# A graph layer on one core: first-order key sums per head in one PSUM bank, query rows scaled on ScalarE

**Profiler page.** The page is one execution under the profiler, slowest core; times in us unless marked ns, Lnnn a source line. Parts: engine busy times, 40 slices in busy tenths (PEclk is TensorE's granted clock), DMA queues, the critical chain, the costliest instruction groups (busy, mean ns, idle before and its releaser), DMA issues.

```text
span 2669.9 us, 43343 instructions
## 1 busy us (share of the span) xinstructions
PE 2028.6 (76%) x11987; PEld 1327.7 (50%) x12035; DVE 1525.0 (57%) x3840; ACT 1116.9 (42%) x3117; POOL 1413.7 (53%) x1315
## 2 busy tenths in 40 slices
PE   4656767788888887877878888888764699999940
PEld 3434543455555543443434434444554588888840
DVE  6888887788888884433333434443443333333348
ACT  3635541333333333443444544444343244444433
POOL 1263443677776774555656665665265355533333
PEclk8768888799999998888888988998755799999975
DMA  7300000233323232222323332337564455555574
GB/s 273 124 30 24 27 28 23 77 85 90 88 87 90 85 87 62 87 85 78 89 87 94 90 94 86 93 97 82 126 202 135 104 94 95 95 95 94 95 182 158
DMA packets 163353, 254.66 MB, mean 95 GB/s; under 512 B 27025, under 2 KB 123667, under 8 KB 163188
## 3 DMA queue, kind: packets, MB, share of 16 engines
q0 software_dynamic: 66864, 150.75, 23.6%
q1 hardware_dynamic: 93364, 99.37, 12.4%
q10 hardware_dynamic: 2960, 2.57, 0.3%
HBM read 188.61 MB, written 63.98 MB: 95 GB/s over the span
## 4 chain that ended last, share of the span: by engine, by line
PE 43%; DVE 6%; another core or an unknown queue 5%; issue 5%; ACT 2%; DMA 1%; SPq 1%; DVEq 0%; POOL 0%; POOLq 0%; ACTq 0%
PE b L1793 10%; PE bqk L2055 8%; PE bank L2035 8%; PE bank L1910 5%; PE bqk L1921 3%; PE b L1805 2%; PE bank L1995 1%; PE b L2025 1%; DVE st L1115 1%; PE bqk L1957 1%; PE bqk L1928 1%; PE bqk L1929 1%; DVE acc L1352 1%; PE bqk L1950 1%
## 5 line engine op out<-in xcount | busy, mean ns | idle before, releaser
L767 POOL DMA_INDIRECT big<-xn_dram,big x880 | 902.0, 1025 | 523.2 <-issue 216.2
L1793 PE MATMUL b<-big 128*128 128x256 f32 x1760 | 500.9, 413 | 42.3 <-DVE acc L1352 20.5
L1793 PEld LDWEIGHTS b<-big 128*128 128x128 f32 x1760 | 328.4, 202 | 269.0 <-issue 129.4
L1352 DVE TENSOR_TENSOR acc<-acc,b 128x256 f32 x440 | 182.9, 416 | 424.5 <-PE b L1793 208.9
L907 ACT ACTIVATE big<-big 128x128 f32<-128x128 f32 x880 | 280.0, 394 | 118.3 <-PE b L1793 61.9
L796 POOL DMA_INDIRECT sum_dram<-mid,idxy x113 | 175.3, 1551 | 279.6 <-ACT mid L1022 214.9
L2055 PE MATMUL bqk<-big,mid 128*128 x896 | 223.1, 392 | 27.6 <-issue 26.2
L2035 PEld LDWEIGHTS bank<-late,mid 128*128 128x128 f32 x1808 | 222.6, 194 | 5.9
L2035 PE MATMUL bank<-late,mid 128*128 128x128 f32 x1808 | 222.9, 277 | 0.0
L962 ACT ACTIVATE big<-bank 128x512 f32<-128x512 f32 (+1 forms) x208 | 106.5, 577 | 276.4 <-remote 166.7
L2055 PEld LDWEIGHTS bqk<-big,mid 128*128 128x128 f32 x896 | 162.1, 191 | 66.3 <-issue 47.9
(11 more groups left out here) (331 smaller groups left out, 3486.0 us busy)
## 6 DMA issues: line engine op xcount, KB each, us to landing
big<-w SPq DMA_DIRECT2D x32, 512.0 KB
mid<-z_dram SPq DMA_DIRECT2D x114, 130.0 KB, 2.1
mid<-b SPq DMA_DIRECT2D x113, 128.0 KB
big<-xn_dram,big POOLq DMA_INDIRECT x880
sum_dram<-mid SPq DMA_DIRECT2D x19, 640.0 KB, 13.5
big<-sum_dram SPq DMA_DIRECT2D x18, 640.0 KB, 9.6
acc<-x_pad SPq DMA_DIRECT2D x10, 640.0 KB, 6.1
xn_dram<-big SPq DMA_DIRECT2D x9, 640.0 KB
```

The source lines that it names most:

```text
L767: pool.indirect_dma_start(out=gx[t % GB], out_offset=None, in_=xn_dram, in_offset=bass.IndirectOffsetOnAxis(ap=dstA[:, t:t + 1], axis=0)). ...
L1352: v.tensor_tensor(mine, mine, ps_pair[p % 2][:, 0:C], ALU.add).then_inc(s_add, 1)
L1793: a = pe.matmul(ps_pair[p % 2][:, 0:C], wd[t % (2 * EB)], gx[t % GB], start=(j == 0), stop=(j == 1))
```

**Starting point.**

- median of 3 runs: 2666.37 us (2664.69 to 2680.48)
- profiled execution: time, span: 2671.67 us, 2669.9 us
- busy: TensorE, VectorE, ScalarE, GpSimd: 2028.6, 1525.0, 1116.9, 1413.7 us
- mean granted clock of TensorE, share of full: 0.862
- 740 to 880 us (key turns): TensorE, VectorE, ScalarE, GpSimd busy: 118.33, 120.15, 52.31, 101.16 us of 140; clock 0.98
- 460 to 600 us (key turns): the same: 111.24, 112.59, 45.34, 91.56 us of 140; clock 0.88
- first-order matmuls, 470 to 1,000 us (L1824, L1826): mean 380 ns and 274 ns, 168 records of each
- last key products end, first query transposes start: 1011.3 us, 1028.97 us

**Computes.**

```python
qkv = (x @ Wqkv.T + bqkv).reshape(B, N, 3, H, D)      # H = 8 heads, D = 32
qn = _normalize(q * scale) * (scale * temperature)
kn = _normalize(k) * scale
vN = v1 / N                                           # v1 = a column of ones, then v
kv_mod = einsum('bhni,bhnj,bhne->bhije', kn, kn, vN)  # second order
kv = einsum('bhnd,bhne->bhde', kn, vN)                # first order
vsum = sum(vN, axis=-2)
y = 0.5 * einsum('bhni,bhnj,bhije->bhne', qn, qn, kv_mod) + scale**2 * einsum('bhnd,bhde->bhne', qn, kv) + scale**4 * vsum
y = y[..., 1:] / y[..., :1]
out = y.reshape(B, N, H * D) @ Wproj.T + bproj
```

**Change tried.** The first-order sums are now taken head by head: eight matmuls of 64 stationary columns (the head's values and keys) by 65 moving ones (keys, a one, squared keys), heads in pairs one above the other in bank 2, in the place of four matmuls with 128 stationary columns over banks 2 and 3. Values, keys, the one and the squares of a head lie side by side in `vk`. The query rows are scaled by ScalarE with one activation per head (L1413 is gone from VectorE). In the finish the head blocks are brought to their places by 32 small matmuls, and VectorE spreads them over the heads.

```diff
@@ -52,6 +52,8 @@
 LW = DUMMY + NBK * CAP
 BIG = 16384
 DW = 48
+VK = 3 * D + 1
+LG = 2 * D + 1
 NK = NBK
 QB = 4
 NQB = (NK + QB - 1) // QB
@@ -216,14 +218,12 @@
         nrm = part([P, 2 * H])
         rn = part([P, 2 * H])
         kd = [part([P, H, DW]) for _ in range(2)]
-        KX = 1 + 2 * P
-        kx = [part([P, 2, KX]) for _ in range(2)]
-        vb = [part([P, C]) for _ in range(2)]
+        vk = [part([P, H, VK]) for _ in range(2)]
         kk0 = part([P, H, 16, D])
         over = used[0]
         used[0] = either
         fin = [part([P, 512]) for _ in range(2)]
-        ling = [part([P, 386]) for _ in range(2)]
+        ling = part([P, 772])[:, 0:H // 2 * LG]
         selT = part([P, 4, P])
         m2T = [part([P, 4, P]) for _ in range(2)]
         m16 = [part([P, P]) for _ in range(2)]
@@ -404,6 +404,7 @@
         ps_rec = [(b6, b7)[k][:, 0:P] for k in range(2)]
         ps_bp = bank[2][:, 0:C]
         ps_Y = bqk[:, 0:512]
+        ps_mom = [bqk[:, P * a:P * (a + 1)] for a in range(2)]
         ps_X = bqk[:, 512:1024]
         ps_zT = [b6[:, 0:C], b7[:, 0:C]]
         ps_lg = [bank[0][:, 0:U * X], bank[3][:, 0:U * X]]
@@ -917,7 +918,7 @@
                 act.wait_ge(s_bias, s + 2)
                 if s >= 2:
                     act.wait_ge(s_acc, s - 1)
-                act.activation(vb[k], bqk[:, 2 * C:3 * C], ACT.Copy).then_inc(s_vb, 1)
+                act.activation(vk[k][:, :, 0:D], bqk[:, 2 * C:3 * C].rearrange("p (h d) -> p h d", h=H), ACT.Copy).then_inc(s_vb, 1)
                 act.activation(sq, qkvb, ACT.Square).then_inc(s_sq, 1)
                 answer(NORM_ASKS + s, nrm, ss, ACT.Sqrt)
                 if s < NK - 1:
@@ -925,11 +926,14 @@
                 if s >= SKIP:
                     offsets(2 * (s - SKIP) + 3)
                 act.wait_ge(s_kd, s + 1)
-                kh = kd[k][:, :, 0:D].rearrange("p (a h) d -> p a h d", a=2)
-                act.activation(kx[k][:, :, 1:1 + P].rearrange("p a (h d) -> p a h d", h=4), kh, ACT.Copy)
-                act.activation(kx[k][:, :, 1 + P:KX].rearrange("p a (h d) -> p a h d", h=4), kh, ACT.Square).then_inc(s_kx, 1)
+                act.activation(vk[k][:, :, D:2 * D], kd[k][:, :, 0:D], ACT.Copy)
+                act.activation(vk[k][:, :, 2 * D + 1:VK], kd[k][:, :, 0:D], ACT.Square).then_inc(s_kx, 1)
+                for h in range(H):
+                    mine = slice(D * h, D * (h + 1))
+                    act.activation(rows[:, s, mine], qkvb[:, mine], ACT.Copy, scale=rn[:, h:h + 1]).then_inc(s_qr, 1)
 
             act.wait_ge(s_pz, 16)
+            act.wait_ge(s_xnst, 16 * NU)
             evac_xT(0, 0)
             for s in range(NK):
                 if s == SKIP:
@@ -1329,10 +1333,6 @@
                     link(v.tensor_scalar(rpk[:, 1, :], rpk[:, 0, :], 127, None, ALU.bitwise_and))
                     v.tensor_copy(locA[:, cols], rpk[:, 1, :]).then_inc(s_recs, 1)
 
-            def qrow(t):
-
-                return flat(rows[:, ds(t, 1), :])
-
             def weights(q):
 
                 if 4 * q < 2 * EP:
@@ -1384,6 +1384,7 @@
                 if s:
                     v.wait_ge(s_kk, s)
                     v.wait_ge(s_sq, s)
+                    v.wait_ge(s_qr, H * s)
                 v.tensor_tensor(qkvb, bqk[:, 0:2 * C], bqkv_b, ALU.add).then_inc(s_bias, 1)
                 if s >= SKIP:
                     weights(e // 2 + 2)
@@ -1399,19 +1400,13 @@
                 link(v.tensor_tensor(rn, rn, fac, ALU.mult))
                 if s == NK - 1:
                     link(v.tensor_scalar(rn[:, H:2 * H], rn[:, H:2 * H], vmask, None, ALU.mult))
-                qh = qkvb[:, 0:C].rearrange("p (h d) -> p h d", h=H)
                 kh = qkvb[:, C:2 * C].rearrange("p (h d) -> p h d", h=H)
-                rq = rn[:, 0:H].unsqueeze(2)
                 rk_ = rn[:, H:2 * H].unsqueeze(2)
                 if s >= 2:
                     v.wait_ge(s_acc, s - 1)
                     v.wait_ge(s_kx, s - 1)
                 mark(v.tensor_tensor(kd[k][:, :, 0:D], kh, rk_.broadcast_to([P, H, D]), ALU.mult))
                 mark(v.tensor_tensor(kd[k][:, :, D:DW], kh[:, :, 0:16], rk_.broadcast_to([P, H, 16]), ALU.mult))
-                if s == 0:
-                    v.wait_ge(s_xnst, 16 * NU)
-                v.tensor_tensor(qrow(s).rearrange("p (h d) -> p h d", h=H), qh, rq.broadcast_to([P, H, D]), ALU.mult
-                                ).then_inc(s_qr, 1)
                 join()
                 v.sem_inc(s_kd, 1)
                 for h in range(3):
@@ -1427,29 +1422,32 @@
             def finish_moments():
 
                 v.wait_ge(s_acc, NK)
+                v.wait_ge(s_qr, H * NK)
                 for a in range(2):
                     mark(v.tensor_scalar(fin[a], bank[a][:], 0.5, None, ALU.mult))
-                    mark(v.tensor_copy(ling[a], bank[2 + a][:, 0:386]))
+                mark(v.tensor_copy(ling, bank[2][:, 0:H // 2 * LG]))
                 join()
                 for a in range(2):
                     mark(v.tensor_scalar(fin[a][:, 480:512], fin[a][:, 480:512], 0.5, None, ALU.mult))
                 join()
                 v.sem_inc(s_fin, 1)
-                for a in range(2):
-                    at = ling[a]
-                    mark(v.scalar_tensor_tensor(out=gram[a], in0=at[:, KX + 1:KX + 1 + P], scalar=0.5, in1=blk, op0=ALU.mult, op1=ALU.mult))
-                    mark(v.tensor_scalar(gvec[a], at[:, KX:KX + 1], SCALE ** 2, None, ALU.mult))
-                    mark(v.tensor_scalar(cvec[a], at[:, 0:1], SCALE ** 4, None, ALU.mult))
                 v.wait_ge(s_finT, 1)
                 for a in range(2):
                     mark(v.tensor_copy(m2T[a].rearrange("p g f -> p (g f)"), bank[a][:]))
                 mark(v.tensor_copy(selT.rearrange("p g f -> p (g f)"), bank[3][:]))
                 join()
                 v.sem_inc(s_m2T, 1)
+                heads = [P, 4, D]
+                blk4 = blk.rearrange("p (j d) -> p j d", j=4)
                 for a in range(2):
-                    mark(v.scalar_tensor_tensor(out=linT[a], in0=bank[2][:, P * a:P * (a + 1)], scalar=SCALE ** 2, in1=blk,
+                    wide = [ps_mom[a][:, 33 * m:33 * m + D].unsqueeze(1).broadcast_to(heads) for m in range(3)]
+                    mark(v.scalar_tensor_tensor(out=gram[a].rearrange("p (j d) -> p j d", j=4), in0=wide[0], scalar=0.5, in1=blk4,
                                                 op0=ALU.mult, op1=ALU.mult))
-                    mark(v.tensor_scalar(m16[a], bank[2][:, 2 * P + P * a:2 * P + P * (a + 1)], 0.5, None, ALU.mult))
+                    mark(v.tensor_scalar(gvec[a], ps_mom[a][:, D:D + 1], SCALE ** 2, None, ALU.mult))
+                    mark(v.scalar_tensor_tensor(out=linT[a].rearrange("p (j d) -> p j d", j=4), in0=wide[1], scalar=SCALE ** 2, in1=blk4,
+                                                op0=ALU.mult, op1=ALU.mult))
+                    mark(v.tensor_scalar(m16[a].rearrange("p (j d) -> p j d", j=4), wide[2], 0.5, None, ALU.mult))
+                    mark(v.tensor_scalar(cvec[a], ps_mom[a][:, 99:100], SCALE ** 4, None, ALU.mult))
                 v.wait_ge(s_corr, 1)
                 join()
                 for a in range(2):
@@ -1596,7 +1594,7 @@
             v.wait_ge(s_zz, 16 * (NU + 2))
             v.wait_ge(s_accb, NU)
             for k in range(2):
-                link(v.memset(kx[k][:, :, 0:1], 1.0))
+                link(v.memset(vk[k][:, :, 2 * D:2 * D + 1], 1.0))
             for s in range(SKIP):
                 key_turn(s)
             unpack()
@@ -1816,15 +1814,14 @@
                 if part_ < 2:
                     for j in range(4):
                         h = 4 * part_ + j
-                        pe.matmul(bank[part_][D * j:D * (j + 1), :], vb[k][:, D * h:D * (h + 1)],
+                        pe.matmul(bank[part_][D * j:D * (j + 1), :], vk[k][:, h, 0:D],
                                   kk[k][:, h].rearrange("p s i -> p (s i)"), start=(s == 0), stop=(s == NK - 1),
                                   skip_group_check=True)
                 else:
-                    for c in range(2):
-                        pe.matmul(bank[2 + c][:, 0:KX], vb[k][:, P * c:P * (c + 1)], kx[k][:, c, :], start=(s == 0), stop=False,
-                                  skip_group_check=True)
-                        a = pe.matmul(bank[2 + c][:, KX:KX + 1 + P], kx[k][:, c, 1:1 + P], kx[k][:, c, 0:1 + P], start=False,
-                                      stop=(s == NK - 1), skip_group_check=True)
+                    for h in range(H):
+                        r, o = 2 * D * (h % 2), LG * (h // 2)
+                        a = pe.matmul(bank[2][r:r + 2 * D, o:o + LG], vk[k][:, h, 0:2 * D], vk[k][:, h, D:VK],
+                                      start=(s == 0 and h < 2), stop=(s == NK - 1), skip_group_check=True)
                     a.then_inc(s_acc, 1)
 
             def turn_xn(s):
@@ -1880,8 +1877,14 @@
             for c in range(2):
                 for g in range(4):
```

(11 more changed lines are left out.)

**Predicted.** The prediction took VectorE to set the pace in the 49 key turns. Its terms, -10 (VectorE), -3 (edge-sum waits) and +1 (finish), summed to -12 us, giving 2654 us, range 2642 to 2667.

**Effect.** The edit hardly moved the run time (+0.47%).

| | before | after |
|---|---|---|
| median of 30 runs each | 2671.79 us (2655.25 to 2691.55) | 2685.04 us (2668.37 to 2704.52) |
| profiled execution, span | 2669.9 us | 2676.4 us |
| mean granted clock of TensorE | 0.862 | 0.847 |

Ratio after to before 1.0047, 95% interval 1.003 to 1.0064: 8 to 17 us slower. The forecast was 12 us faster, 2654 us.

A forecast was written before the change was run, and what follows sets the result against it.

The forecast's parts named there:

- shorter first-order matmuls cost nothing: Key turns with edges: TensorE idles 2.09 us until VectorE's last product of keys, so shorter matmuls only lengthen that idle time.
- The term for VectorE, 10 us: Key turns: without the 0.42 us query-row scaling on VectorE, 0.20 us a turn comes back, 10 us in 49 turns.
- The term for shorter waits of VectorE on edge sums, 3 us: Key turns: first-order part falls from 772 to 520 streamed columns; of 31.9 us of VectorE waits, 3 us come back.
- The rival that was nearly right: Key turns with edges: TensorE, idle longer, gets the low clock more often; 0.5 us more in 43 turns, about 2676 us.
- the eight query activations: Key turns, ScalarE: about 1.8 us added a turn behind the squares of the keys, ending in time and costing nothing.
- the finish: After the key turns: small matmuls and moved VectorE operations about +2 us, less about 1 us; net +1 us.

**Why the forecast was wrong.**

**The side was wrong.** The forecast was 12 us faster; 30 runs each gave 2685.04 us against 2671.79, a ratio of 1.0047. What brings this is the first-order sums per head: with them alone, the query rows left on VectorE, the ratio was 1.0044 (1.0019 to 1.0068); with the query rows on ScalarE alone it was 1.0012 (0.999 to 1.0033). How the sums bring it is shown for a small part, in the turns; the rest is open.

**The step that failed: shorter first-order matmuls cost nothing.** The forecast reasoned that TensorE waits for VectorE at the end of a turn anyway, so that shorter first-order matmuls only lengthen this wait while the clock is high, and it gave back 3 us for them. They alone made the kernel 0.44% slower, about 12 us. The wait did grow, from 1.9 us to 2.3 to 2.8 us in over half of the turns, and behind it the first matmuls of a turn ran at the lower clock in 19 turns instead of 3 (eight records in 1.93 us instead of 1.07). The row on which the forecast read TensorE's idle time was itself one of the 3: its eight records took 1.78 us. What TensorE does next comes later after a slow start, and VectorE, which waits for the edge sums, with it. Changed kernel, timeline of all engines, a turn that starts slow:

```profile
722.86 1.84 PE L1817 MATMUL bank<-big 128*32 128x512 f32 x8 [2.58 <-DVE big L1370]
...
724.63 2.00 PE L1791 MATMUL b<-big 128*128 128x256 f32 x4
...
726.78 0.42 DVE L1352 TENSOR_TENSOR acc<-acc,b 128x256 f32 x1 [1.10 <-PE b L1791]
...
728.65 2.85 PE L1840 MATMUL bqk<-big,mid 128*128 128x512 f32 x8
```

and the kernel before:

```profile
729.69 1.06 PE L1819 MATMUL bank<-mid,big 128*32 128x512 f32 x8 [1.88 <-DVE mid L1370]
...
730.68 1.14 PE L1793 MATMUL b<-big 128*128 128x256 f32 x4
...
733.44 0.42 DVE L1352 TENSOR_TENSOR acc<-acc,b 128x256 f32 x1 [0.94 <-PE b L1793]
...
733.83 2.85 PE L1843 MATMUL bqk<-big,mid 128*128 128x512 f32 x8
```

The projection to q, k and v starts 5.79 us after the turn's first matmul in place of 4.14, and VectorE waits 0.16 us longer at the first edge sum.

**What the slow starts cost.** Of turns 8 to 47 of the changed kernel, the 18 that start slow take 12.33 us on average, the 16 that start fast behind an idle time 12.13 us. That makes, as an estimate from this one trace, 18 x 0.2 = 3.6 us of a loss of 13. Most of it sits in five turns of 12.7 to 12.8 us, in which the projection starts 7.0 to 7.1 us after the first matmul and VectorE waits twice, 1.3 and 0.3 to 0.4 us. In the others a slow start costs next to nothing: the medians are 12.10 and 12.06 us. So slow starts do not explain why the median turn grew from 11.97 to 12.07 us, where the query rows alone had brought it to 11.865: turns of the changed kernel at full clock from end to end still take 12.03 us. A matmul of no use in each turn of the changed kernel took the median turn to 11.83 us and 40 turns from 488.2 to 479.3 us. How much of that the clock gives, and how much the later place of the work behind this matmul, no run separates.

**The clock is not the whole loss.** With that filler the clock over all runs was back (0.873 against 0.871 of the kernel before), yet the changed kernel stayed at 1.0042 (1.0013 to 1.0071); the sums alone with the filler gave 1.0023 (0.9993 to 1.0053) against 1.0044 without. And the kernel before with two of its four first-order matmuls left out had a lower clock (0.853 against 0.860) and 13 slow starts, and was not slower, 0.9979 (0.9957 to 1.0002). With six of the eight heads' sums left out of the sums per head, again with 13 slow starts, the ratio was 1.0011 (0.9983 to 1.0039).

**Open: where the rest is.** Not shown to matter: the place of the buffers (0.9997, 0.9978 to 1.0016, with the same shift), and by itself the number of TensorE instructions in a turn (1.0, 0.9972 to 1.0028). The finish takes 36.0 us against 36.1, and without its 32 small matmuls the sums alone still gave 1.0028 (1.0003 to 1.0053). That the 64-column matmuls themselves cost VectorE or the edges something, at full clock, fits these numbers and has no run of its own. Nor were the stages behind the turns compared in more than one execution. The query halves, whose code is the same, differ most from trace to trace: on one chip 812.7 us (query rows alone), 832.7 us (sums alone) and 823.4 us (changed kernel with filler), at granted clocks of 0.93, 0.90 and 0.90, in executions of 2606.0, 2648.3 and 2628.7 us. The intervals are as wide as the remainder, and several small shares are as good an account as one.

**The term for VectorE, 10 us, was twice too large.** Taken off was an operation of 0.42 us, and 0.20 us were counted for it. Measured in the turns without edges: 9.48 to 9.38 us with the query rows alone, 0.10 us. The reason is the gap in front of the products. The forecast took 0.03 us from a pair of small operations; here the products start 0.15 us after the end of the 128-column operation that they wait for (409.93 + 0.28 to 410.36). In 49 turns that is 5 us, and even these did not show in the whole time (1.0012).

**The term for shorter waits of VectorE on edge sums, 3 us, did not come.** All these waits together went from 58.0 us to 60.9, in one trace each. (The row that the forecast read, 31.9 us over 34 waits, is a part of them, and went to 38.0 over 46; but a part of that is waits that the profile puts under another name in the kernel before.) Less work for TensorE did not make its edge sums come sooner: the first of a turn stands right behind the idle time, at the lower clock where that has fallen.

**The rival that was nearly right, and how far that was luck.** The forecast named the lower clock as the strongest way to the other side, priced it at 0.5 us in each of 43 turns and came to 2676 us; the measured ratio on the forecast's 2666 us gives 2679. The side and the first half of the mechanism were right. The price was not: the median turn grew by 0.10 us and the key turns in sum by 3.6 us, not 21. That the total is near is luck. The loss of 0.5% lies within the 1% to either side to which the forecast gave 0.90.

**Right were two smaller terms.** ScalarE does the eight query activations in 1.8 us, and with the rows alone no loss is clear of the noise. And the finish came out even, 36.1 to 36.0 us, where 1 us was forecast.

**What to carry to other kernels.**

Before work is taken off an engine that waits, look at how long it waits in one piece and what it does right behind: TensorE's idle time is not free if the next matmuls lie on the way to the engine that sets the pace, and an idle time that grows from 1.9 to 2.5 us can bring them to half speed. But price it by comparing slow and fast turns of the same trace before it is called the cause: here that gave under a third of the loss. Look at more than one turn for an idle time; the row taken here was from one of the few turns with a slow start. Count a removed operation by the distance of the starts around it and by the gap that its removal opens in front of a dependent one, not by its length. Where the expected gain is a few tenths of a per cent, take one part at a time with enough runs: one trace scattered here by more than the whole effect.

**What the runs showed of the hardware that was not expected.**

- The granted clock at a turn's start followed the idle time before it, but not strictly. In the sums per head alone with the matmul of no use, every start behind an idle time of up to 2.1 us was fast, and the one slow start stood behind 2.34 us; behind 2.3 to 2.8 us both kinds occur in the same kernel, the changed one.
- A slow start cost the turn 0.05 us (medians, 12.10 against 12.06 us) or, in five of 18 turns, some 0.7 us, by how much later the projection began: 5.6 to 5.8 or 7.0 to 7.1 us after the first matmul, against 4.15.
- The products of keys started 0.15 us after the end of the operation of 128 columns that they depend on, while dependent operations started 0.03 us after one of 16 columns and after a reduction over 512 (724.70 + 0.69 to 725.42 us in the changed kernel). Size alone is not the reason, then; in front of the products the program also joins two operations and raises a semaphore.
- Eight matmuls of 64 stationary by 65 moving columns in float32 (16 records) took 0.62 us from their start to the start of the next (756.37 to 756.99 us), where the four that they replace took 1.31 us (872.70 to 874.01 us in the kernel before): this part of TensorE's work fell by half, and the kernel got slower.
- Four matmuls of one moving column (8 records) took 0.63 us by their length, the eight of 65 columns 0.69.
